# A four-layer residual network with per-batch conditioning: layers 0 and 1 merged into one weight, and the way into the first batch rewritten

## The edit

Layers 0 and 1 are applied as one weight. With W0' = layer 0's mixed weight and W1' = identity + base + 2 x LoRA, x (I + W0') W1' is x (W1' + W0' W1'), and the bias becomes one vector for each batch. For each batch, W0' is turned with TensorE transposes, multiplied with W1' in fp32 products, added to W1', split and applied once. The LoRA products of all four batches are fp32 products and come first. In the first batch's way in, the low parts of the twelve first weight splits are made by VectorE between its other work (the last five behind layer 2 and in the first shared slots) instead of by GpSimd; the constants are loaded ahead on ScalarE's queue and x behind layer 0's weights; TensorE's warming products read a constant instead of x; a small Silu is run early; the first unit of layer 2 and of the shared ones waits for each half of its weight by itself. The core of the diff:

```diff
-W0_LOADS = ((0, 2), (2, 4), (4, 6), (6, 7), (7, 8))
+W0_LOADS = ((0, 1), (1, 2), (2, 4), (4, 6), (6, 7), (7, 8))
...
-AT_B, AT_EFF, AT_L0, AT_L1 = 2, 7, 9, 13
-W0_AT = {1: range(0, 1), 2: range(1, 3), 3: range(3, 5), 4: range(5, 7), 5: range(7, 9), 6: range(9, G + 3)}
+AT_W1, AT_TURN, AT_PROD, AT_APP = 1, 8, 10, 13
+W0_STEPS = G + 1
+W0_AT = {1: range(0, 1), 2: range(1, 3), 3: range(3, 5), 4: range(5, 7), 5: range(7, 8), 6: range(8, W0_STEPS)}
...
         def first_up_products(...)
...
-            products_by_chunk(pe, [
-                (ps[par][:, :], lambda k, c=c: w_h[:, c + k * P:c + k * P + P],
-                 lambda k, c=c: w_l[:, c + k * P:c + k * P + P])
-                for ps, c in ((act_ps, 0), (lin_ps, LIN0))], x_h, x_l, x_first, (act_ready, lin_ready))
+            targets = ((act_ps[par], 0, act_ready), (lin_ps[par], LIN0, lin_ready))
+            for k in range(KD):
+                pe.wait_ge(x_high, x_first + (k + 1))
+                if k == 0:
+                    pe.wait_ge(weight_high, w_no + 1)
+                for ps, c, _ in targets:
+                    nc.tensor.matmul(ps[:, :], w_h[:, c + k * P:c + k * P + P], x_h[:, k, :], start=k == 0, stop=False)
...
...
+        def effective_products(pe, b):
+
+            pe.wait_ge(b_scaled, b + 1)
+            for m in range(KD):
+                last = nc.tensor.matmul(EFF_PS[b][:, m * D:(m + 1) * D], lora_sb[:, C_A + m * P:C_A + (m + 1) * P],
+                                        b_f[:, b, :], start=m == 0, stop=m == KD - 1)
+            return last
...
+        def base_products(pe, ps):
+
+            pe.wait_ge(ident_made, 2)
+            pe.wait_ge(base_loaded, 16)
+            for m in range(KD):
+                nc.tensor.matmul(ps[:, m * D:(m + 1) * D], ident[:, :], base_sb[:, m * D:(m + 1) * D],
+                                 start=False, stop=False, skip_group_check=True)
+                last = nc.tensor.matmul(ps[:, m * D + m * P:m * D + (m + 1) * P], ident[:, :], ident[:, :],
+                                        start=False, stop=m == KD - 1, skip_group_check=True)
+            return last
...
+        def turn_w0(pe, m, ps, mixed):
+
+            pe.wait_ge(w0_step, mixed)
+            for k in range(KD):
+                last = nc.tensor.transpose(ps[:, m * D + k * P:m * D + (k + 1) * P], w0_sum[:, m, k * P:(k + 1) * P],
+                                           ident[:, :])
+            last.then_inc(w0_turned, 1)
+
+        def merged_products(pe, b, m, ps, w1):
+
+            pe.wait_ge(w0_t_stored, KD * b + m + 1)
+            for k in range(KD):
+                last = nc.tensor.matmul(ps[:, m * D:(m + 1) * D], w0_t[:, m, k, :],
+                                        w1[:, k * D:(k + 1) * D], start=k == 0, stop=k == KD - 1)
+            last.then_inc(prod_done, 1)
+
+        def apply_products(pe, b):
+
+            def cols(m):
+                return slice(m * P, (m + 1) * P)
+            for k in range(KD):
+                pe.wait_ge(weff_high, KD * b + k + 1)
+                pe.wait_ge(x_high, x_no(b, 0, k) + 1)
+                for m in range(KD):
+                    nc.tensor.matmul(aux_ps[m][:, :], weff_h[:, k, cols(m)], xf_h[:, 0, k, :], start=k == 0, stop=False)
+                if k < KD - 1:
+                    pe.wait_ge(x_split, x_no(b, 0, k) + 1)
+                    for m in range(KD):
+                        nc.tensor.matmul(aux_ps[m][:, :], weff_h[:, k, cols(m)], xf_l[:, 0, k, :], start=False, stop=False)
+                    pe.wait_ge(weff_split, KD * b + k + 1)
+                    for m in range(KD):
+                        nc.tensor.matmul(aux_ps[m][:, :], weff_l[:, k, cols(m)], xf_h[:, 0, k, :], start=False, stop=False)
+            k = KD - 1
+            for m in range(KD):
+                if m == 0:
+                    pe.wait_ge(weff_split, KD * b + KD)
+                nc.tensor.matmul(aux_ps[m][:, :], weff_l[:, k, cols(m)], xf_h[:, 0, k, :], start=False, stop=False)
+                if m == 0:
+                    pe.wait_ge(x_split, x_no(b, 0, KD))
+                nc.tensor.matmul(aux_ps[m][:, :], weff_h[:, k, cols(m)], xf_l[:, 0, k, :], start=False, stop=True)\
+                    .then_inc(app_done, 1)
...
+        def front_out_high(act, b):
+
+            for m in range(KD):
+                act.wait_ge(app_done, KD * b + m + 1)
+                nc.scalar.activation(xf_h[:, 1, m, :], aux_ps[m][:, :], ACT.Identity,
+                                     bias=front_bias_at(m, b)).then_inc(x_high, 1)
+
+        def store_w0_t(act, b, m, ps):
+            act.wait_ge(w0_turned, KD * b + m + 1)
+            nc.scalar.activation(w0_t[:, m, :, :], ps[:, m * D:(m + 1) * D], ACT.Copy).then_inc(w0_t_stored, 1)
+
+        def high_weff(act, b, k):
+            act.wait_ge(weff_added, KD * b + k + 1)
+            nc.scalar.activation(weff_h[:, k, :], weff_f[:, k, :], ACT.Copy).then_inc(weff_high, 1)
...
+        def input_low(dve, b, k):
+            dve.wait_ge(x_high, x_no(b, 0, k) + 1)
+            low_part(0, k).then_inc(x_split, 1)
+
+        def front_out_low(dve, b):
+
+            for m in range(KD):
+                dve.wait_ge(x_high, x_no(b, 1, m) + 1)
+                nc.vector.tensor_scalar(x_f[:, m, :], aux_ps[m][:, :], front_bias_at(m, b), None, ALU.add)\
+                    .then_inc(x_updated, 1)
+                dve.wait_ge(x_updated, update_no(b, 1, m) + 1)
+                low_part(1, m).then_inc(x_split, 1)
...
+        def add_w1(dve, b):
+            dve.wait_ge(prod_done, KD * b)
+            src = w1_more[:, b - 1, :] if isinstance(b, int) else w1_more[:, bass.ds(b - 1, 1), :]
+            nc.vector.tensor_tensor(w1_f[:, :], src, base_sb, ALU.add).then_inc(w1_added, 1)
+
+        def add_weff(dve, b, m, ps, w1):
+            dve.wait_ge(prod_done, KD * b + m + 1)
+            nc.vector.tensor_tensor(weff_f[:, m, :], ps[:, m * D:(m + 1) * D], w1[:, m * D:(m + 1) * D], ALU.add)\
+                .then_inc(weff_added, 1)
+
+        def low_weff(dve, b, k):
+            dve.wait_ge(weff_high, KD * b + k + 1)
+            nc.vector.tensor_tensor(weff_l[:, k, :], weff_f[:, k, :], weff_h[:, k, :].bitcast(F32), ALU.subtract)\
+                .then_inc(weff_split, 1)
...
+            pe.wait_ge(warm_set, 1)
+            for _ in range(18):
+                nc.tensor.matmul(aux_ps[0][:, 0:D], warm[:, 0:P], warm, start=True, stop=True)
+            turn_lora(pe, aux_ps[1])
+            effective_products(pe, 0)
+            base_products(pe, EFF_PS[0]).then_inc(eff_done, 1)
+            for b in range(1, B):
+                effective_products(pe, b).then_inc(eff_done, 1)
+            pe.wait_ge(mask_loaded, 16)
+            pe.wait_ge(a_t_stored, 1)
+            b0_lora_products(pe, lin_ps[1])
+            pe.wait_ge(w1_stored, 1)
+            for m in range(KD):
+                turn_w0(pe, m, (aux_ps[0], aux_ps[1])[m], MASKED[m])
+            for m in range(KD):
+                merged_products(pe, 0, m, (lin_ps[0], out_ps[0])[m], w1_f)
+            front_bias_products(pe, lin_ps[1])
+            apply_products(pe, 0)
+            pe.wait_ge(w1_stored, B)
+            pe.wait_ge(front_bias_done, KD)
...
+                        if s == AT_TURN:
+                            for m in range(KD):
+                                turn_w0(pe, m, aux_ps[0], w0_no(b + 1, W0_STEPS))
+                        if s == AT_PROD:
+                            pe.wait_ge(w1_added, b + 1)
+                            for m in range(KD):
+                                merged_products(pe, b + 1, m, aux_ps[1], w1_f)
+                        if s == AT_APP:
+                            pe.wait_ge(weff_added, KD * (b + 2))
+                            apply_products(pe, b + 1)
...
-            front_low(pool, 0, 0)
...
-            for no in range(U2 + U3):
-                split_low(pool, no, lead_places(no))
+            nc.gpsimd.memset(warm.bitcast(F32), 1.0).then_inc(warm_set, 1)
+            nc.gpsimd.memset(ident[:, :], 1.0).then_inc(ident_made, 1)
+            pool.wait_ge(ident_made, 1)
+            nc.gpsimd.affine_select(out=ident[:, :], in_=ident[:, :], pattern=[[-1, P]], base=0, channel_multiplier=1,
+                                    compare_op=ALU.is_equal, fill=0.0).then_inc(ident_made, 1)
...
+            act.dma_start(lora_sb[:, 0:LORA], consts[:, 0:LORA]).then_inc(lora_loaded, 16)
+            act.dma_start(const_sb[:, C_W:], consts[:, LORA + C_W:]).then_inc(base_loaded, 16)
+            act.dma_start(const_sb[:, C_MASK:C_W], consts[:, LORA + C_MASK:LORA + C_W]).then_inc(mask_loaded, 16)
...
+            for b in range(B):
+                store_w1(act, b)
+            nc.scalar.activation(table_probe[:, :], ranked[:, 0, 0:1], ACT.Silu).then_inc(tables_warm, 1)
+            store_w0_t(act, 0, 0, aux_ps[0])
+            store_w0_t(act, 0, 1, aux_ps[1])
+            act.wait_ge(x_moved, 16)
+            round_x(act, 0)
+            high_weff(act, 0, 0)
```

(209 more changed lines are left out.)

241 lines of the change are left out of this document (78 added, 163 removed).

## What the kernel has to compute

```python
# L0: weight of each batch mixed from 8
w_bot = einsum('bg,got->bot', cond, weight * mask)
x = x + einsum('bnt,bot->bno', x, w_bot) + bias
# L1: base weight and LoRA of 8 experts, rank 16
x = x + einsum('btc,oc->bto', x, W_base) + b_base \
      + 2 * einsum('bter,eor,be->bto', einsum('btc,erc->bter', x, As), Bs, cond)
# L2: one expert of 8 for each batch (argmax of cond), hidden size 512
x = x + (silu(x @ Wu[e].T + bu[e]) * (x @ Wg[e].T + bg[e])) @ Wd[e].T + bd[e]
# L3: top 2 of 8 experts by softmax(cond) and a shared one, hidden size 1024
x = x + sum(w[e] * mlp(x, e) for e in top2) + mlp(x, shared)   # mlp: (gelu(x@g) * (x@u)) @ d
```

## The kernel as it stood

| | us |
|---|---|
| median of 3 runs | 519.35 |
| lowest and highest | 518.29, 521.04 |
| span of the profiled execution | 516.6 |

### Profiler output for the unedited kernel

How to read it: one execution, slowest core, us unless ns; L and a number is a source line. 1 busy time by engine, 2 the same in 40 slices (tenths; PEclk the granted TensorE clock), 3 DMA queues, 4 the chain that set the end, 5 groups by cost and what they waited for, 6 DMA issues and landing times.

```text
span 516.6 us, 6524 instructions
## 1 busy us (share of the span) xinstructions
PE 494.1 (96%) x2178; PEld 406.8 (79%) x2178; DVE 374.4 (72%) x570; ACT 176.9 (34%) x269; POOL 31.1 (6%) x22
## 2 busy tenths in 40 slices
PE   3858999999999999999999999999999999999997
PEld 3536788888888888888888888888888888888885
DVE  5898798668667698677666778696766864666664
ACT  3452423424433323324344142343344221333330
POOL 4495000000000000000000000000000000000000
PEclk9998999999999999999999999999999999999999
DMA  8653111213233110231323210122132210121001
GB/s 306 264 183 124 62 42 61 63 62 123 67 117 95 69 41 0 69 114 61 122 71 111 92 50 0 61 87 96 61 122 87 96 42 0 62 67 56 1 1 41
DMA packets 9952, 41.93 MB, mean 81 GB/s; under 512 B 1744, under 2 KB 1744, under 8 KB 9936
## 3 DMA queue, kind: packets, MB, share of 16 engines
q1 hardware_dynamic: 8208, 37.53, 21.0%
q10 hardware_dynamic: 1728, 4.20, 2.3%
HBM read 39.62 MB, written 2.10 MB: 81 GB/s over the span
## 4 chain that ended last, share of the span: by engine, by line
PE 91%; DVE 6%; DMA 1%; issue 1%; SPq 0%; ACT 0%; DVEq 0%
PE lin_ps L183 9%; PE lin_ps L184 9%; PE lin_ps L185 9%; PE act_ps L183 9%; PE act_ps L184 9%; PE act_ps L185 9%; PE out_ps L183 8%; PE out_ps L184 8%; PE out_ps L185 8%; PE aux_ps L183 1%; PE aux_ps L184 1%; PE aux_ps L185 1%; DVE w_sum L432 1%; DMA w_raw<-w_dram 1%; DVE xf_l L388 1%; PE aux_ps L267 1%
## 5 line engine op out<-in xcount | busy, mean ns | idle before, releaser
L329 ACT ACTIVATE act_out<-act_ps 128x512 f32<-128x512 f32 x96 | 57.4, 598 | 254.4 <-PE act_ps L185 247.5
L369 DVE SCALAR_TENSOR_TENSOR hid_f<-act_out,cur_mix,lin_ps 128x512 f32<-128x512 f32 x64 | 47.9, 749 | 75.7 <-PE lin_ps L185 75.3
L382 DVE TENSOR_TENSOR hid_l<-hid_f,hid_h 128x512 fp32r<-128x512 f32 x112 | 79.1, 706 | 3.9
L304 DVE TENSOR_TENSOR ring_l<-raw,ring_h 128x768 fp32r<-128x768 f32 x76 | 72.4, 952 | 0.0
L298 ACT ACTIVATE ring_h<-raw 128x768 fp32r<-128x768 f32 x80 | 66.9, 839 | 0.0
L380 DVE CAST hid_h<-hid_f 128x512 fp32r<-128x512 f32 x112 | 50.6, 451 | 4.9
L183 PE MATMUL act_ps<-x_h,ring_h 128*128 128x512 f32 x128 | 49.8, 389 | 0.0
L184 PE MATMUL act_ps<-x_h,ring_l 128*128 128x512 f32 x128 | 49.8, 389 | 0.0
L185 PE MATMUL act_ps<-x_l,ring_h 128*128 128x512 f32 x128 | 49.8, 389 | 0.0
L183 PE MATMUL lin_ps<-x_h,ring_h 128*128 128x512 f32 x128 | 49.8, 389 | 0.0
L184 PE MATMUL lin_ps<-x_h,ring_l 128*128 128x512 f32 x128 | 49.8, 389 | 0.0
(11 more groups left out here) (197 smaller groups left out, 866.7 us busy)
## 6 DMA issues: line engine op xcount, KB each, us to landing
raw<-w_dram SPq DMA_DIRECT2D x44, 768.0 KB, 4.4
x_f<-x_dram ACTq DMA_DIRECT2D x4, 512.0 KB, 4.2
out_dram<-out_sb ACTq DMA_DIRECT2D x8, 256.0 KB, 2.1
w_raw<-w_dram SPq DMA_DIRECT2D x3, 512.0 KB, 6.3
const_sb<-consts_dram SPq DMA_DIRECT2D x2, 256.0 KB, 7.0
w_raw<-w_dram SPq DMA_DIRECT2D x2, 256.0 KB, 7.4
const_sb<-consts_dram SPq DMA_DIRECT2D x1, 258.0 KB, 7.3
bias_sb<-bias_dram SPq DMA_DIRECT2D x4, 5.0 KB, 3.4
```

Source lines behind the costliest of these rows:

```text
L304: eng.tensor_tensor(l, src, h.bitcast(F32), ALU.subtract).then_inc(weight_split, 1)
L329: nc.scalar.activation(act_out[:, par, :], act_ps[par][:, :], ACT.Gelu_apprx_tanh).then_inc(act_done, 1)
L369: ins = nc.vector.scalar_tensor_tensor(out=hid_f[:, par, :], in0=act_out[:, par, :], scalar=cur_mix[:, e:e + 1], in1=lin_ps[par][:, :], op ...
L382: nc.vector.tensor_tensor(hid_l[:, buf, :], hid_f[:, par, :], hid_h[:, buf, :].bitcast(F32), ALU.subtract).then_inc(hid_split, 1)
```

## A guess before measuring

TensorE never idles from the first shared unit (53.66 us) until the tail, so that unit's start plus TensorE's own work after it sets the end. 519.35 - 12 - 3 + 1.5 = about 505.5 us, range 501 to 510.5.

## Measured

Change in run time: -1.6%.

| | before | after |
|---|---|---|
| median, us (4 runs each) | 519.17 | 510.08 |
| lowest and highest, us | 518.29, 521.04 | 509.69, 512.74 |
| ratio of after to before | | 0.9836, 95% interval 0.9806 to 0.9866 |
| span of the profiled execution, us | 516.6 | 507.5 |
| layer 2 of batch 0 begins, us | 25.39 | 23.93 |

A forecast was written before the change was run, and what follows sets the result against it.

The forecast's parts named there:

- this loss: Layer 2 of batch 0: 28 us for products filling 16.5, the rest waiting; with GpSimd emptied, 16.5 plus 3.5 us.
- TensorE's own work: Three later batches: each loses 3.5 us of products, gains about 2.6 us of fp32 work; 3 us less in all.
- layer 2 was to begin at 21.5 us: Batch 0's way in: one application replaces two and their exchange of x; layer 2 starts at 21.5 instead of about 25.3.
- what VectorE's new load costs: First five shared slots: splits, copy of x and weight mixing meet on VectorE, 4.3 to 5.5 us a slot; charged 1.5 us.
- its case of a slower kernel: VectorE becomes batch 0's path, splits (11.4 us) eat the 12, fp32 products cost double; ends near 521; slower 0.03.

## Review

### Why the prediction was right in kind and wrong in size

**The main cause of the 9 us is that VectorE no longer runs beside GpSimd.** Before, GpSimd made the low parts of the twelve first weight splits while VectorE carried layer 2 of the first batch. With these splits moved to VectorE, and layers 0 and 1 left as two, the kernel took 510.8 us, ratio 0.9838, where the full change has 510.08 and 0.9836. In that run the small operations that weigh the experts moved too, from ahead of layer 2 to behind its second unit. With everything of the change kept, this place too, but the splits put back on GpSimd the kernel took 521.9, 0.4% more than before. And with the full change kept and twelve GpSimd subtractions of the same size added whose results nobody reads, it took 527.2. Part of these last two times is TensorE's clock, which was at half for longer: its mean was 0.977 and 0.987 in the profiled executions against 0.997. But even their fastest runs, 520.4 and 525.0 us, are more than 10 us above the full change. So it is neither where the splits' results are waited for, nor how long a split takes, but that VectorE's instructions stand while a GpSimd instruction runs: a cast of 128x512 takes 0.43 us alone and up to 2.08 beside it, an operation of four elements on each partition 1.65 instead of 0.16.

Layer 2 of the first batch took 28.3 us before and 19.5 after, for 72 products that fill 16.5. TensorE's waits in it were 8.1 us before, all of them for VectorE, and are 0.9 now. The longest stood behind the ten small operations that weigh the experts: VectorE spent 8.9 us on them (29.52 to 38.45) and spends 1.5 now. VectorE and TensorE before (start us, us, engine, line, operation):

```profile
29.72 1.67 DVE L767 TENSOR_TENSOR top_p<-exps,inv_sum 128x4 f32<-128x4 f32 x2
31.42 1.70 DVE L769 TENSOR_TENSOR top_sum<-top_p 128x4 f32<-128x4 f32 x1
33.15 0.18 DVE L771 RECIPROCAL inv_top<-top_sum 128x4 f32<-128x4 f32 x1
...
35.03 1.67 DVE L776 TENSOR_SCALAR top_ws<-top_w 128x8 f32<-128x8 f32 x1
...
39.25 0.53 PE L183 MATMUL lin_ps<-xf_h,ring_h 128*128 128x512 f32 x1 [4.32 <-DVE hid_f L373]
```

and VectorE after:

```profile
34.58 0.24 DVE L848 TENSOR_TENSOR top_p<-exps,inv_sum 128x4 f32<-128x4 f32 x2
34.85 0.16 DVE L850 TENSOR_TENSOR top_sum<-top_p 128x4 f32<-128x4 f32 x1
35.05 0.18 DVE L852 RECIPROCAL inv_top<-top_sum 128x4 f32<-128x4 f32 x1
...
35.53 0.17 DVE L857 TENSOR_SCALAR top_ws<-top_w 128x8 f32<-128x8 f32 x1
```

Behind the wait of 4.3 us the next nine products came about 0.43 us apart instead of 0.23, which cost another 1.9 us.

Not every instruction stretched. With the splits put back, the hidden product with one operand in PSUM keeps its 0.74 us and a reciprocal of four elements its 0.17 while GpSimd works without a break, and the subtraction of two SBUF operands goes from 0.69 to 2.2 us. The Trainium skill says in "SBUF — State Buffer", section "SBUF: two separate sides", that VectorE and GpSimd share a port pair under an exclusive lock, held for a whole instruction, and that VectorE needs it with two SBUF inputs (against a GpSimd instruction that reads SBUF, as all of these do) or in a two-port mode. The trace agrees for the subtractions and for the hidden product; which mode the cast ran in no view shows.

**Right: this loss was seen and priced.** The forecast read the stretched casts and low parts in the profile before and let layer 2, its pipeline end and its update take 20.0 us once GpSimd is empty; they took 19.53 (23.93 to 43.46). It did not say whether the slow splits or the stretched VectorE was the loss, and it did not name the weighing of the experts, behind which the longest wait stood.

**Right: TensorE's own work.** The forecast had each later batch lose 3.5 us of products and gain 2.6 of fp32 work, 3 us less in all. The trace has 1.73 us for the four fp32 products of a batch and 0.66 for its four turns, 2.4 together (start us, us, what, from the chain that ended last):

```profile
74.25 0.66 PE aux_ps L310 x4
...
83.13 1.73 PE aux_ps L318 x8
```

With the waits taken away, the stretch from the first shared unit to the end was 459.8 us long against 462.9 before: 3.2 us less.

**Wrong: layer 2 was to begin at 21.5 us; it began at 23.93.** The forecast put in nothing for a slow clock. TensorE, which runs out of work at 10.9 us and waits for the mixed weight until 14.6, then ran the fp32 products from 16 to 19 us at a granted clock of 0.50. With 28 warming products in that gap the clock stayed at 1.00, layer 2 began at 21.96 and the kernel took 507.8 us; the 0.5 us that are left have no run of their own. The profile before had the clue: a gap of TensorE between 34.9 and 39.3 us, and a clock of 0.70 on average from 40 to 45.

**Wrong: what VectorE's new load costs.** The forecast charged 1.5 us, in the first shared slots, where splits, x's copy and weight mixing meet, and nothing in the later passes. That crowd cost only one wait of 0.6 us by the record; with the splits moved alone the stretch behind the first shared unit grew by 0.9 us. The larger cost lay elsewhere and came three times over: in each of the three passes that prepare a next batch TensorE is to apply the merged weight in slot 13 (a slot holds the work of one unit), but VectorE makes the low part only in slot 12 behind that slot's hidden product and split, and TensorE stands about 1.2 us. The stretch behind the first shared unit grew from 462.9 to 464.0 us, 4.3 more than without these waits. With turn, product and application one, one and two slots later the kernel took 505.1 us; with the warming products too, 503.5.

The forecast wanted layer 2 to begin 3.9 us earlier, to take 8.3 less, and the stretch behind it to shrink by 1.5: 13.7 us in all. The start missed by 2.4, the stretch by 2.6, and layer 2 did better by 0.5, so 4.6 us are missing and the span became 9.1 shorter. (The forecast's terms add up to 505.85, not 505.5, and its case of a slower kernel, with 11.4 of the 12 us eaten and 5 us of fp32 work on top, to about 524, not 521.) That case did not come: in layer 2 the chain that ended last does run over VectorE nearly all the way, but TensorE's waits there are 0.9 us.

As built, the rest of the change, the merged layers above all, brought nothing that stands out of the noise (510.08 against 510.8 us): the 1.5 us by which layer 2 starts earlier are for the most part given back by the waits. Which part of the rewritten way in brings those 1.5 us was not tried.

### What to carry to other kernels

Before work is handed to an idle GpSimd, look at what VectorE does at that time: if it reads two SBUF operands or casts from SBUF to SBUF, each of its instructions, however small, can take as long as GpSimd's, and VectorE alone may be the faster of the two arrangements (here by nearly 9 us in 519). Chains of tiny operations suffer most: ten of them took 8.9 us instead of 1.5. Where TensorE is full, a new hand-over must be placed so that its last producer, not its first, is done a slot ahead; here a wait of 1.2 us in each pass outweighed the 1.1 us of products that the pass saved. And an estimate of a way in needs TensorE's gaps on its list: after one of 3.7 us here, and one of 4.3 us in the kernel before, products ran at half clock.

### What the runs showed of the hardware

- An operation of 128x4 elements on VectorE took 1.65 us beside a GpSimd subtraction of 128x768, and 0.16 us without; a reciprocal of 128x4, between two such operations, took 0.18 in both cases. A multiplication of 128x8 by a constant, with one input in SBUF, took 1.66 and 0.17. So the waiting does not go by the size of the operation.
- The blocking is mutual: in the kernel before GpSimd's splits took 1.80 to 2.28 us each, and the one that started at 40.78 us, while VectorE subtracted from 40.54 to 41.23, took 2.13. Where VectorE had splits of its own to do they took 2.2 us on average (11.02 us for five).
- An fp32 product of 128x256 is two records in the trace and takes 0.43 us (1.73 us for four), nearly as much as two fp32r products of 512 columns (0.23 each); four fp32 turns of 128x128 took 0.66 us.
